# A block with attention and a ternary feed-forward: ScalarE sums 20 early weight units, block buffers live longer, four loads behind x tiles

## The diff under test

Between the first stage's tiles, 30 sum units are done rather than 10: from tile 6 on each tile has one on VectorE, as before, and two on ScalarE (Abs with an accumulated row sum). Units 4 to 24 are loaded three behind one x tile. Each block now takes the buffer that has been free the longest among those it may use: 4 up to unit 33, then 12, of which the eight in the later place of the gate weights drop out one by one from unit 96 to 124 instead of all at 96. On GpSimd the load of the value weights is issued behind the statistics of two x tiles, and the loads of j_bf, of the bias table and of the second queries' and keys' weights behind those of ten. The steps at which the means are taken stay.

```diff
-U_EARLY = 10
+U_EARLY = 30
+def by_scalar(u):
+    return u < U_EARLY and u % 3 != 0
+def units_of(scalar, u):
+    return sum(1 for i in range(u + 1) if by_scalar(i) == scalar)
+def buffers(u):
+    if u < U_EARLY + 4:
+        return range(4)
+    return [k for k in range(12) if k < 4 or u < 96 + 4 * (k - 4)]
 def block_slots():
-    order = list(range(4, 12)) + list(range(4))
-    slots = [u % 4 if u < 14 or u >= 96 else order[(u - 14) % 12] for u in range(NU)]
+    for u in range(NU):
+        k = min(buffers(u), key=lambda i: last.get(i, i - NU))
+        slots.append(k)
...
+        def unit_done(E, u):
+            if by_scalar(u):
+                E.wait_ge(a_wu, units_of(True, u))
+            else:
+                E.wait_ge(v_wu, units_of(False, u))
...
             for t in range(4, NT):                       # SyncE
                 E.wait_ge(v_xn, t - 3)
                 E.dma_start(out=x_sb[:, t % 4, :], in_=x_in[t * 128:(t + 1) * 128, :]).then_inc(l_x[t % 4], 16)
-                load_block(t - 4)
+                for u in range(*((t - 4, t - 3) if t < 8 else (max(4, 3 * t - 23), max(4, 3 * t - 20)))):
+                    load_block(u)
...
-            for kc in range(8):                          # GpSimd, ahead of its loop over tiles
-                E.dma_start(out=wv_bf[:, kc, :], in_=wvT[kc * 128:(kc + 1) * 128, :]).then_inc(l_wv, 16)
-            E.dma_start(out=j_bf[:], in_=j_in).then_inc(l_j, 16)
-            E.dma_start(out=rpb_dram, in_=rpbmt).then_inc(l_rpb, 16)
-            load_qk(1)
...
+                if t == 1:                               # at the end of tile t
+                    for kc in range(8):
+                        E.dma_start(out=wv_bf[:, kc, :], in_=wvT[kc * 128:(kc + 1) * 128, :]).then_inc(l_wv, 16)
+                if t == 9:
+                    E.dma_start(out=j_bf[:], in_=j_in).then_inc(l_j, 16)
+                    E.dma_start(out=rpb_dram, in_=rpbmt).then_inc(l_rpb, 16)
+                    load_qk(1)
...
             def ternary(u):                              # VectorE
-                    if i == 0:
-                        E.wait_ge(v_wu, 96)
+                    if i % 4 == 0:
+                        unit_done(E, u - 1)
...
-                if t == 0:                               # VectorE, scaling of the q bias
+                if t == 2:
...
-                if t >= NT - U_EARLY:
-                    weight_unit(t - (NT - U_EARLY))
+                if t >= 6:
+                    weight_unit(3 * (t - 6))
...
+            def sum_block(u):                            # ScalarE
+                _, mat, i = unit(u)
+                E.wait_ge(l_ch[SLOT[u]], 16 * TURN[u])
+                n = units_of(True, u)
+                if n > 2:
+                    E.wait_ge(a_wu, n - 2)
+                E.activation(c1[:, n % 2, :], held(u), AF.Abs, scale=1.0, accum_out=wacc[:, mat, i:i + 1]).then_inc(a_wu, 1)
...
+                if t >= 6:                               # ScalarE, after tile t's eviction
+                    sum_block(3 * (t - 6) + 1)
+                    sum_block(3 * (t - 6) + 2)
```

More of the change, by code:

```diff
@@ L61 @@
 NU = 32 * len(UNITS)
-U_EARLY = 10
+U_EARLY = 30
[7 more added lines that the diff above has]
+    return [k for k in range(12) if k < 4 or u < 96 + 4 * (k - 4)]
 def block_slots():
-    order = list(range(4, 12)) + list(range(4))
-    slots = [u % 4 if u < 14 or u >= 96 else order[(u - 14) % 12] for u in range(NU)]
-    before, turn, last, count = [], [], {}, {}
-    for u, k in enumerate(slots):
+    slots, before, turn, last, count = [], [], [], {}, {}
+    for u in range(NU):
+        k = min(buffers(u), key=lambda i: last.get(i, i - NU))
+        slots.append(k)
         before.append(last.get(k))
@@ L175, in build @@
         l_ch, v_wu, v_c1, s_st = sems("l_ch", 12), sem("v_wu"), sem("v_c1"), sems("s_st", 4)
-        v_wsum, v_mean = sem("v_wsum"), sem("v_mean")
+        v_wsum, v_mean, a_wu = sem("v_wsum"), sem("v_mean"), sem("a_wu")
         l_wp, l_wu, l_wd, t_wd = sem("l_wp"), sem("l_wu"), sems("l_wd", 4), sem("t_wd")
@@ L301, in load_block @@
                 if BEFORE[u] is not None:
-                    E.wait_ge(v_wu, BEFORE[u] + 1)
+                    unit_done(E, BEFORE[u])
                 elif u >= 4:
@@ L317, in store_block @@
                 k = staged(u)
-                E.wait_ge(v_wu, u + 1)
+                unit_done(E, u)
                 E.dma_start(out=AP((None, wu_dram, wd_dram)[mat].tensor, at, [[step, 128], [1, 1024]]),
                             in_=stage[:, k % 4, :]).then_inc(s_st[k % 4], 16)
-            for u in range(NT - 4, NU):
+            for u in range(3 * NT - 23, NU):
                 load_block(u)
@@ L661, in tensor_program @@
             E.wait_ge(l_wu, 32)
-            E.wait_ge(v_wu, 128)
+            unit_done(E, 127)
             E.wait_ge(a_exp, NG)
@@ L718, in sum_block @@
                 if i == 31:
-                    E.wait_ge(v_wu, u + 1)
+                    unit_done(E, u)
+                    if mat == 0:
+                        unit_done(E, U_EARLY - 1)
                     E.tensor_reduce(wsum[:, mat:mat + 1], wacc[:, mat, :], AX.X, OP.add).then_inc(v_wsum, 1)
@@ L728, in below @@
                 if k >= 2:
-                    E.wait_ge(v_wu, u - 1)
+                    unit_done(E, u - 2)
                 E.tensor_scalar(c1[:, k % 2, :], held(u), nth[:, mat:mat + 1], None, OP.is_lt).then_inc(v_c1, 1)
@@ L875, in vector_program @@
             E.wait_ge(l_bc, 48)
-            E.wait_ge(v_wu, NU)
+            unit_done(E, NU - 1)
             own.inc(E.tensor_scalar(yb[:], xr[:], rsx[:, 0:1], nbx[:, 0:1], OP.mult, OP.add))
```

## The computation

```python
# x: (8, 2048, 1024) f32, 16 heads of 64, inner width 4096
def attn(x, W_w, W_b, proj_w, proj_b, ln_g, ln_b, rpb):
    q, k, v = split(x @ W_w.T + W_b)
    a = q @ k.T / sqrt(1024)               # causal mask, then + relative bias
    o = softmax(mask(a) + bias(rpb)) @ v
    y = x + o @ proj_w.T + proj_b
    return layernorm(y) * ln_g + ln_b

def weight_quant(w):                       # one scale for a whole matrix
    scale = 1.0 / clip(mean(abs(w)), 1e-05)
    return clip(round(w * scale), -1.0, 1.0) / scale
def act_quant(x):                          # one scale for a row
    scale = 127.0 / clip(max(abs(x), axis=-1), 1e-05)
    return clip(round(x * scale), -128.0, 127.0) / scale
def bitlinear(x, w): return einsum('bsi,oi->bso', act_quant(x), weight_quant(w))

def ffn(x, w_gate, w_up, w_down):
    return bitlinear(silu(bitlinear(x, w_gate)) * bitlinear(x, w_up), w_down)

x = x + layernorm(attn(layernorm(x)))
x = x + layernorm(ffn(layernorm(x)))
```

## Where the time went without the edit

| what | value |
|---|---|
| median of 3 runs | 1371.31 us (1367.4 to 1463.38) |
| profiled execution, its own time | 1358.87 us |
| its span, slowest core (core 1) | 1357.3 us (others 1341.3 to 1356.2) |
| granted TensorE clock, mean of each core | 0.971 to 0.978 |
| PE / DVE / ACT / POOL busy | 1229.4 / 819.0 / 585.9 / 246.1 us |
| DMA in the span | 243.14 MB, mean 179 GB/s |

### Profiler output for the unedited kernel

The page is one execution under the profiler, slowest core; times in us unless marked ns, Lnnn a source line. Parts: engine busy times, 40 slices in busy tenths (PEclk is TensorE's granted clock), DMA queues, the critical chain, the costliest instruction groups (busy, mean ns, idle before and its releaser), DMA issues.

```text
span 1357.3 us, 24043 instructions; the slowest of 8 cores (1341.3 to 1357.3 us)
## 1 busy us (share of the span) xinstructions
PE 1229.4 (91%) x8070; PEld 499.4 (37%) x8070; DVE 819.0 (60%) x1138; ACT 585.9 (43%) x739; POOL 246.1 (18%) x388
## 2 busy tenths in 40 slices
PE   1789999999999999437999999999999999999984
PEld 0344232333333322113444444444444444444431
DVE  3674656677776774746555665576557655765530
ACT  1222878888878888312132223322332233223320
POOL 4221110111211112020121122112211222122102
PEclk9999999999999999768999999999999999999997
DMA  9658999966788889621366556565646465645463
GB/s 194 186 171 168 307 301 329 295 192 222 206 235 246 254 254 301 209 86 27 83 154 149 162 126 142 152 165 138 148 133 174 129 148 132 178 126 147 122 160 115
DMA packets 202823, 243.14 MB, mean 179 GB/s; under 512 B 92480, under 2 KB 166336, under 8 KB 202704
## 3 DMA queue, kind: packets, MB, share of 16 engines
q1 hardware_dynamic: 196128, 222.41, 58.6%
q0 software_dynamic: 5520, 14.99, 5.9%
q10 hardware_dynamic: 1056, 4.19, 1.0%
HBM read 212.38 MB, written 16.91 MB: 169 GB/s over the span
## 4 chain that ended last, share of the span: by engine, by line
PE 53%; DMA 28%; DVE 11%; issue 5%; POOL 2%; ACT 1%; SPq 1%; DVEq 0%; POOLq 0%; ACTq 0%
PE ps_g L641 16%; PE ps_u L644 16%; PE ps_dn L656 15%; DMA chunk<-wuT 7%; DMA chunk<-wgT 6%; DMA chunk<-wdT 5%; DMA x_sb<-x 4%; PE ps_pj L612 4%; DMA chunk_more<-wdT 3%; DVE stage L745 3%; DVE wacc L716 2%; PE ps_v L528 2%; DVE wg_sb L745 2%; DMA chunk_more<-wuT 1%; PE ps_sm L544 1%
## 5 line engine op out<-in xcount | busy, mean ns | idle before, releaser
L972 ACT ACTIVATE p_sb<-ps_s 128x1024 bf16<-128x1024 f32 (+1 forms) x320 | 280.4, 901 | 47.1 <-PE ps_s L582 37.5
L641 PE MATMUL ps_g<-wg_sb,xq_fm 128*128 128x512 fp8e4 x1024 | 245.2, 383 | 50.5 <-DMA xq_fm<-xq_tm 48.7
L656 PE MATMUL ps_dn<-wd_sb,gq_fm 128*128 128x512 fp8e4 x1024 | 238.7, 382 | 13.4 <-ACT ob L1032 12.7
L644 PE MATMUL ps_u<-wu_sb,xq_fm 128*128 128x512 fp8e4 x1024 | 243.7, 381 | 0.0
L840 DVE TENSOR_TENSOR gu<-g_act,ps_u 128x512 f32<-128x512 bf16 x128 | 87.5, 683 | 225.5 <-ACT g_act L1020 225.0
L1020 ACT ACTIVATE g_act<-ps_g,rsg 128x512 bf16<-128x512 f32 x128 | 86.8, 682 | 295.6 <-PE ps_u L644 294.6
L641 PEld LDWEIGHTS ps_g<-wg_sb,xq_fm 128*128 128x128 bf16 x1024 | 100.3, 98 | 174.3 <-issue 56.7
L656 PEld LDWEIGHTS ps_dn<-wd_sb,gq_fm 128*128 128x128 bf16 x1024 | 100.5, 98 | 137.2 <-issue 19.3
L644 PEld LDWEIGHTS ps_u<-wu_sb,xq_fm 128*128 128x128 bf16 x1024 | 100.7, 98 | 122.9 <-issue 3.6
L730 DVE TENSOR_SCALAR c<-chunk,nth 128x1024 bf16<-128x1024 f32 x96 | 77.6, 809 | 86.4 <-DMA chunk<-wdT 33.6
L577 PE MATMUL ps_s<-oT,k_sb 64*64 64x512 bf16 (+3 forms) x1280 | 121.0, 367 | 5.5 <-ACT p_sb L972 1.9
(11 more groups left out here) (100 smaller groups left out, 1146.9 us busy)
## 6 DMA issues: line engine op xcount, KB each, us to landing
wd_sb<-wd_q SPq DMA_DIRECT2D x128, 512.0 KB, 4.2
chunk<-wgT SPq DMA_DIRECT2D x50, 512.0 KB, 5.1
chunk<-wuT SPq DMA_DIRECT2D x44, 512.0 KB, 6.2
chunk<-wdT SPq DMA_DIRECT2D x42, 512.0 KB, 5.5
chunk_more<-wdT SPq DMA_DIRECT2D x22, 512.0 KB, 19.6
chunk_more<-wuT SPq DMA_DIRECT2D x20, 512.0 KB, 19.9
x_sb<-x SPq DMA_DIRECT2D x16, 512.0 KB, 6.5
out<-ob SPq DMA_DIRECT2D x16, 512.0 KB, 2.9
```

What stands on the lines that cost most here:

```text
L641: E.matmul(ps_g[k % 2][:], xq_fm[:, t % 2, kc, :], wg_sb[:, kc, k * 512:(k + 1) * 512], start=(kc == 0), stop=(kc == 7))
L644: mm = E.matmul(ps_u[k % 2][:], xq_fm[:, t % 2, kc, :], wu_sb[:, kc, k * 512:(k + 1) * 512], start=(kc == 0), stop=(kc == 7))
L656: mm = E.matmul(ps_dn[:, fh * 512:(fh + 1) * 512], gq_fm[:, kc, :], wd_sb[:, pi % 4, kc - 4 * i, fh * 512:(fh + 1) * 512], start=(kc == 0) ...
L972: E.activation(p_sb[:, gg % 3, :, 0:n], ps_s[gg % 2][:, :, 0:n], AF.Exp, scale=1.0).then_inc(a_exp, 1)
```

## On the chip

Slower: a run takes 0.74% more time than it did.

The changed kernel takes 1377.38 us (median of 14 runs, 1366.6 to 1390.45), against 1364.74 us for the kernel before in the same jobs. The ratio is 1.0074 with a 95% interval of 1.0045 to 1.0102: 0.7% slower, where 1346 us had been forecast. Every ratio in this text compares only the executions in which no die of the chip ran slower at a lower granted clock, while the medians are over all executions, so the ratio of two medians can differ from the ratio given. The profiled execution took 1376.82 us.

What follows compares the result with a forecast made beforehand. The prediction held that the feed-forward's first matmuls wait for unit 191 and VectorE's chain behind it. The gate quant's 21 us and the first stage's 4 us made 25 us of gain: 1346 us, between 1333 and 1362.

Steps and rivals of the forecast that it cites:

- What bounds the kernel: Before the feed-forward: its first matmuls wait for unit 191 and VectorE's chain; up to some 40 us to be had.
- The early sums win nothing: Before the gate quant: sums end some 40 us sooner, but VectorE then waits for the mean's fixed attention step.
- the 40 us: In attention: how much sooner the sums were to end, with 20 sum units taken away from it.
- The gate quant: First 32 quant units: with blocks already in up to 11 buffers, they end 21 us sooner, 359 instead of 380.
- the second mean: In attention: fixed at step 165, near 359 us, so the gate quant ends then and not at 352.
- The first stage: Before attention: x tiles land sooner, value weights perhaps later, 9 MB more pass the queues; 4 us gained, by estimate.
- the other side: First stage: three blocks behind each x tile hold x tiles and ScalarE's evictions back, 25 us later; 1371 us.
- The up and down quant: The other 64 quant units: they keep four buffers and their pace, and unit 191 ends near 550 us.

Runs made afterwards that it cites:

- the later profile of the same kernel: The changed kernel itself, nothing altered, run again on another chip than its 14 earlier runs: 1364.87 us against 1362.3 for the kernel before, ratio 1.0029.

## Afterwards

### Why the prediction was wrong

The prediction said: the feed-forward starts when the last weight unit is done, the gate quant gains 21 us from the longer-lived buffers, the sums end 40 us sooner but gain nothing since the mean comes at a fixed attention step, and the first stage gains 4 us; in sum 25 us. What happened is 0.7% slower, and the main cause is the first stage: its last value matmul comes at 145.1 instead of 125.3 us on the slowest core, 20 us later where 4 us sooner had been forecast. The fixed step of the mean moves with it, from 286.0 to 305.0. With the longer-lived buffers alone, and the first stage as it was, the kernel took 0.9884 of the time before.

- **What bounds the kernel, right.** The first gate matmul still waits for unit 191 and the chain behind it, which is as long as before: from unit 191's start to the first gate matmul 27.9 us in either kernel (570.4 to 598.3, and 586.6 to 614.5). With the three means taken 15 or 16 steps sooner, and nothing else changed, the first gate matmul came 1 us after the start of attention's last exponential, and the ratio to the kernel before fell to 0.9859.
- **The early sums win nothing, right, but the 40 us were not there.** VectorE waited 22.1 us for the mean on the slowest core. With GpSimd's loads back in their old places it waited 35.3 us on that kernel's slowest core. In the changed kernel, though, the sums themselves end only 5.5 us sooner in the median of the cores, since attention and the sums beside it begin 21 us later; most of the wait is the mean's own delay. With those loads back the sums end 27 us sooner.
- **The gate quant, right in kind, a little too large.** From the mean of the gate matrix to its last quant unit it took 95.1 us on core 1 before (286.0 to 381.1; the prediction read the end at 379.8, where VectorE takes the second mean) and 79.7 after (305.0 to 384.7): 15 us, not 21. The forecast had the second mean, 73 us behind the first, as the limit. On core 1 the end came 7 us behind that mean (377.4), after loads of 6.1 us for the last gate block and 11.6 us for the first up block, which have few buffers again. On core 4 the whole took 73.9 us, as forecast. The buffers alone, put into the kernel before, gave 1343.38 us, and 1346 us had been forecast for the whole change. That these are close is in part chance: the forecast was taken from a kernel before of 1371.31 us, a ratio of 0.982, and the buffers alone gave 0.9884.
- **The first stage, the step that failed.** The prediction gave it 4 us of gain "by estimate" and named 25 us of loss only as the other side. That other side, three blocks behind each x tile holding x tiles and ScalarE back, is what came nearest. The prediction had seen 9 MB more in the queues and TensorE nearly full from 40 us on, and did not add up the bytes against the time. Up to the last value matmul the queues of core 1 moved 22 MB before and move 32 now. From 60 to 120 us the kernel before used 0.56 to 0.69 of the DMA engines at 155 to 178 GB/s, so there was room for a part of them. But the late value weights put a hole in front of it: TensorE waited 11.1 us for them, until 48 us, and as each x tile's load waits for the tile four before it, the engines were busy for 0.35 of 40 to 60 us. Then the share was 0.96 to 1.01 from 80 to 140 us, and ScalarE waited 37.6 us for blocks, in front of the transposes' evictions that TensorE needs. With 10 early sums on VectorE the longer-lived buffers left the stage as it was (122.8 us in the median). Beside them the added blocks alone lengthened it by 6 us, the late loads alone by 8, both together by 20 to 22, each from one profile and so good to some 3 us. With the bytes of the ScalarE blocks taken away, but their instructions and waits kept, the last value matmul came at 127.6 us in the median: it is the bytes and not ScalarE's time. That what was missed in the hole is what then came on top of the blocks fits these numbers and is argued, not shown. Whether the full queues or the four buffers, which each load then holds longer, are the nearer limit was not run.
- **The up and down quant, held to be unchanged, was not on every core.** On core 1 its 63 steps took 199.6 us instead of 187.2, 12 us more, on core 4 179.5 instead of 187.7. In the median of the cores it was 189.1 instead of 185.4. From 380 to 480 us cores 0 to 3 moved 221 to 233 GB/s and cores 4 to 7 moved 232 to 257, at DMA shares of 0.82 to 0.89, where all cores of the kernel before moved 242 to 257 at 0.84 to 0.89, so DMA engines as busy as before moved less on the slow cores. The Trainium skill, "HBM Reference", Specifications (TRN2), says that the two cores of a domain share its bandwidth, with about 358 GB/s for each; no run here shows that share, since all eight cores always ran, and nothing was run that says why the slow ones were slow. In the later profile of the same kernel the pace was 2.99 us a unit in the median (2.90 to 3.04), and that kernel lost 0.3% there instead of 0.7. The cause remains open.

The sum on core 1: the mean comes 19.0 us later, the gate quant is 15.4 us shorter, the rest up to unit 191 takes 12.6 us longer, together 16.2 us later, where 25 us sooner had been forecast. Of the 41 us between the two, 23 are the first stage (4 sooner forecast, 19 later measured), 13 the up and down quant and 6 the gate quant. The span grew by 17.9 us.

### What to carry to other kernels

Before work is moved forward, look for what comes after it at a fixed place in another engine's order: 20 sum units done early were worth nothing while the mean waited for attention step 112, while with steps 96, 150 and 202 the same kernel came out 1.7% below itself in ratio (0.9859 against 1.0029), some 23 us. Even so it is not shown to be faster than the kernel that has only the longer-lived buffers (0.9884): its first stage is longer, so its attention ends 17 us later (last exponential at 570.5 instead of 553.8 us in the median of the cores) and now sets the start of the feed-forward. Loads that are added to a stage have to be added up in bytes against the time that the queues are free, and what is deferred in front of them counts with them, since what a hole in the queues leaves undone early on can fall where they are full. And where a change bundles several parts, time each of them alone: the buffers by themselves gave 1.2%.

### What the runs showed of the hardware

- The DMA engines can be full at different rates. From 20 to 40 us, with the value weights under way, a share of 1.03 moved 223 GB/s on core 1 of the changed kernel, and 80 to 120 us 267 to 268 at 0.96 to 0.98; in attention, from 140 to 280 us, it was 284 at 1.00. The Trainium skill, "Trainium Kernel Development and Optimization", Key Constraints, says that DMAs issued from the SP, ACT and POOL queues run on the same 16 DMA engines and interleave. The trace fits this: the value weights from GpSimd landed 32 us after their last issue (15.7 to 47.7 us), beside SyncE's loads, with the share at 1.03 in 20 to 40 us.
- TensorE's granted clock in windows of the first stage went from 1.00 to 0.74 where it had stood still for 11.1 us, and again to 0.75 in 80 to 100 us, where it was busy for 7.65 us of 20. The first eight gate matmuls took 3.57 us behind the idle time after attention, where the granted clock was 0.50 (580 to 600 us, and 614 to 618, where these matmuls run), the level of 1.2 GHz; where attention ran straight into them they took 1.89 us.
